# ScalarE's order in a scan step: both halves' exponentials first, then copies, norms and silus

**Profiler page.** How to read it: one execution, slowest core, us unless ns; L and a number is a source line. 1 busy time by engine, 2 the same in 40 slices (tenths; PEclk the granted TensorE clock), 3 DMA queues, 4 the chain that set the end, 5 groups by cost and what they waited for, 6 DMA issues and landing times. The chain is left out here.

```text
span 1177.2 us, 14533 instructions
## 1 busy us (share of the span) xinstructions
PE 861.5 (73%) x4024; PEld 563.0 (48%) x4024; DVE 799.6 (68%) x1741; ACT 637.7 (54%) x1007; POOL 710.9 (60%) x619
## 2 busy tenths in 40 slices
PE   4286786855788998778789977668868798725364
PEld 2032332421346766534557653345767788513254
DVE  5478979886867867677877787995635554656501
ACT  1467374572388889549668864244625364313331
POOL 3697878769866557987847587756106631443133
PEclk9698797986889999888889988678979799756577
DMA  9545434336434666745446555332666465100020
GB/s 283 113 123 127 125 105 123 98 98 178 115 112 119 202 185 192 214 119 149 118 137 177 150 172 184 94 94 81 203 203 200 135 173 168 54 24 12 20 69 27
DMA packets 135377, 155.26 MB, mean 132 GB/s; under 512 B 16070, under 2 KB 85823, under 8 KB 135169
## 3 DMA queue, kind: packets, MB, share of 16 engines
q1 hardware_dynamic: 128208, 138.83, 41.5%
q0 software_dynamic: 7088, 15.51, 4.1%
HBM read 134.35 MB, written 23.25 MB: 134 GB/s over the span
## 5 line engine op out<-in xcount | busy, mean ns | idle before, releaser
L559 POOL TENSOR_TENSOR ring<-chan,ring 128x512 f32<-128x512 f32 x256 | 322.8, 1279 | 167.8 <-DVE ps L1178 89.6
L917 PE MATMUL ps<-ring,consts_s 128*128 128x512 f32 x512 | 299.2, 716 | 83.1 <-POOL ring L567 82.9
L668 ACT ACT_TABLE_LOAD x175 | 224.5, 1283 | 57.4 <-PE ps L957 16.6
L707 ACT ACTIVATE ps<-chan,neg_a 128x512 f32<-128x512 f32 x256 | 175.7, 690 | 135.0 <-DVE ring L1186 66.4
L939 PE MATMUL ps<-xgT,w_s 128*112 128x128 f32 x1104 | 202.8, 310 | 49.1 <-DVE act_s L1305 25.4
L917 PEld LDWEIGHTS ps<-ring,consts_s 128*128 128x128 f32 x512 | 108.6, 228 | 214.3 <-POOL ring L567 110.7
L939 PEld LDWEIGHTS ps<-xgT,w_s 128*112 128x112 f32 x1104 | 168.1, 191 | 73.6 <-issue 31.5
L567 POOL TENSOR_TENSOR ring<-ring 128x512 f32<-128x512 f32 x128 | 164.7, 1287 | 0.4
L940 PE MATMUL ps<-sel,bias_s 72*112 72x128 bf16 x552 | 127.7, 231 | 0.0
L1178 DVE TENSOR_TENSOR_SCAN ring<-ps,carry,ring 128x512 f32<-128x512 f32 x64 | 81.9, 1280 | 65.1 <-ACT ps L707 35.9
L1178 DVE TENSOR_TENSOR_SCAN ring<-ps,ring 128x512 f32<-128x512 f32 x64 | 78.0, 1218 | 47.0 <-ACT ps L707 37.3
(11 more groups left out here) (231 smaller groups left out, 1187.5 us busy)
## 6 DMA issues: line engine op xcount, KB each, us to landing
ring<-bc_scratch SPq DMA_DIRECT2D x128, 512.0 KB, 5.7
w_s<-in_w SPq DMA_DIRECT2D x92, 336.0 KB, 3.8
w_s<-in_w SPq DMA_DIRECT2D x92, 168.0 KB, 4.6
xg<-token_scratch SPq DMA_DIRECT2D x20, 256.0 KB, 5.6
expert_scratch<-yo SPq DMA_DIRECT2D x20, 256.0 KB, 5.8
dispatch_scratch<-ring POOLq DMA_DIRECT2D x1, 2064.0 KB, 10.7
chan<-dispatch_scratch SPq DMA_DIRECT2D x8, 258.0 KB, 2.8
res<-in_x SPq DMA_DIRECT2D x8, 256.0 KB, 13.3
```

The costliest lines, as they stand in the source:

```text
L559: G.tensor_tensor(bx[:, g % UR, :], dtu[:, b % 2, h, :], bc[:, m % BCR, 0, :], ALU.mult)\
L668: S.preload_act_table_set(which)
L707: S.activation(dA[:, h, :], dt[:, b % 2, h, :], ACT.Exp, scale=neg_a[:, h, n:n + 1])\
L917: mm(yacc[:, h, :], ident, hc[:, (b * N + n) % CR, h, :], start=False, stop=(n == N - 1)).then_inc(acc_done, 1)
```

**Starting point.**

| what | value |
|---|---|
| time, median of 3 runs | 1182.13 us (1174.69 to 1183.57) |
| profiled execution, its own time | 1178.96 us |
| its span in the trace | 1177.2 us |
| TensorE (PE) busy | 861.5 us, 73% |
| VectorE (DVE) busy | 799.6 us, 68% |
| GpSimd (POOL) busy | 710.9 us, 60% |
| ScalarE (ACT) busy | 637.7 us, 54% |
| table loads on ScalarE (L668) | 175, 224.5 us |
| exponentials of the scan (L707) | 256, 175.7 us, from 41.8 to 804.9 us |

**Reference program.**

```python
dt = softplus(dt_low @ W_dt + b_dt)              # (4, 1024, 256)
A  = -exp(A_log)                                 # (256, 16)
dA = exp(einsum('bld,dn->bldn', dt, A))          # the decays
dB = einsum('bld,bln->bldn', dt, Bm)
def step(h, e):                                  # over l
    a_t, b_t, u_t, c_t = e
    h = a_t * h + b_t * u_t[..., None]
    return h, einsum('bdn,bn->bd', h, c_t)
...
x = x + mamba(layernorm(x))                      # the scan
x = x + top2_experts(layernorm(x))               # 8 experts, gate is a silu
x = x + decayed_linear_attention(layernorm(x))   # 16 heads
x = x + top1_experts(layernorm(x))               # 8 experts, gelu
```

**Patch.** Only the order of ScalarE's list within a step is changed. `keep_state` and the second half's exponential move to the front. The first half's exponential is issued one step earlier, for the next state, right behind it (`parts_at(t, -1)` gives the state of the next step). All copies, norms, silus and the tanh come behind these. Nothing is added or left out, and the other engines' lists stay as they are.

```diff
             for t in range(STEPS):
+                for b, k in parts_at(t, 1):
+                    if 0 <= k < N:
+                        keep_state(b, k)
                 for b, k in parts_at(t, 0):
+                    if 0 <= k < N:
+                        decays(b, k, 1)
+                for b, k in parts_at(t, -1):
                     if 0 <= k < N:
                         decays(b, k, 0)
                 for b, k in parts_at(t, -SCAN0):
...
                 for i, k in batches_at(t, D_E):
                     experts(i, k)
-                for b, k in parts_at(t, 1):
-                    if 0 <= k < N:
-                        keep_state(b, k)
-                for b, k in parts_at(t, 0):
-                    if 0 <= k < N:
-                        decays(b, k, 1)
                 for b, k in parts_at(t, D_C):
                     attention(b, k)
```

**Forecast.** No engine full; scan steps bound by a loop of waits between ScalarE and VectorE. Of 101.2 us of waits for exponentials about a third, 34 us, was counted as gained: 1182 - 34 = 1148 us, range 1110 to 1182 us.

**Effect.** New time over old: 1.0069, so slower.

| | kernel before | kernel after |
|---|---|---|
| time, median of 9 runs | 1180.53 us (1174.69 to 1183.57) | 1186.55 us (1184.58 to 1191.39) |
| ratio, 95% interval | | 1.0069 (1.0046 to 1.0092) |
| span of the profiled execution | 1177.2 us | 1182.8 us |

What follows compares the result with a forecast made beforehand.

Steps and rivals of the forecast that it cites:

- The step that failed: VectorE's waits before scans for ScalarE's exponentials, 101.2 us in 48 first-half and 16 second-half scans; about a third, 34 us, gained.
- The sum for one expert step: Step with an expert tile: VectorE's 1.78 us beside ScalarE's 1.97 us, so VectorE's 1.45 us idle shrinks to about 0.2 us.
- The way to the other side: ScalarE's copies and silus behind exponentials awaiting first scans: 60.4 us of waits grow 30 us, holding up TensorE; about 1212 us.
- A rival that fell: Follow-up forecast: VectorE's product, waiting for the silu ahead of the first scan, eats the gain; moving it gives 1150 to 1168 us.

**Why the prediction was wrong.**

The prediction was 1148 us in a range of 1110 to 1182 us; measured were 1186.55 us, with a ratio to the kernel before of 1.0069 (1.0046 to 1.0092). The range ended at the time of the kernel before, although the prediction itself gave a chance of 0.35 to no gain beyond 1%.

1. **Main cause of the outcome: ScalarE's copies now stand behind both exponentials, and one of them makes up most of the loss.** With the copies and norms back at the head of the step, and the first half's exponential still a step early, the kernel took 1178.32 us, 0.9995 of the kernel before (0.9969 to 1.0022). With nothing but the copy of the next part's 48 rows put back, 0.58 us of work eight times, the ratio was 1.0012 (0.9983 to 1.0042) against 1.0069. Three engines wait for that copy. TensorE makes the next product only after it; ScalarE's next silu needs that product (ScalarE idled 2.15 us there, 0.27 us before); and SyncE's store of the rows waits for it, with the loads of the next states queued behind.

   How the loss divides between these routes is not settled. With the loads put two steps ahead in SyncE's list, GpSimd's wait for them fell from 52.2 us to none and the ratio to 1.0016 (0.9989 to 1.0042). But in the traces the loss sits in states 24 to 43 of the scan's 128 steps, 95.8 us before and 102.8 us after, and only 3.4 of the 52.2 us fell there; with the loads ahead these states still took 101.1 us, with the one copy ahead 95.8 us. TensorE's clock may have a part too. The two matmuls behind the copy took 2.07 us at 0.50 of the full clock after the change and 1.13 us at 0.99 before it, and no run separates this from the late copy. In all three traced kernels with the copy late they took 2.07 to 2.08 us in both rounds of these states (101.1 to 102.8 us for the states); in three with it early 1.11 to 1.13 us (95.8 to 95.9 us). Of the other two with it early, the one without the experts' silu took 2.08 and 1.13 us (96.7 us), and the kernel before with the loads ahead 1.63 and 1.93 us (100.3 us), although its time was that of the kernel before, 0.9995 of it.

2. **The step that failed: that VectorE's wait for the exponentials was time of the kernel.** The prediction took 101.2 us of such waits, counted a third as gain, for which no row stood, and came to 34 us. The gain was nil: with the first half's exponential a step early and the copies left where they were, the ratio was 0.9995. The waits of that kernel show why: scans waited 83.0 us for exponentials, all at the second half (28.0 us before), and the product of the expert tile 22.8 us for the silu (8.4 us before), together 105.8 us against 109.6 us. VectorE's wait for ScalarE moved from one instruction to the next and did not shrink by more than 3.8 us.

3. **The sum for one expert step was near for VectorE's scans and left out the silu ahead of them.** It found 1.78 us of product and scan beside 1.97 us of table load and second exponential, and so a wait shortened from 1.45 to 0.2 us at the second scan. In two such steps of the kernel after, at 425.8 and 432.7 us, that wait was 0.44 and 0.53 us. But both orders give ScalarE the same list: two table loads of 1.28 us, two exponentials of 0.69 us and a silu of 0.49 us, 4.43 us, before the copies. An order that makes VectorE ready sooner does not make the next silu come sooner. The trace line from which the sum took the product already had it waiting 1.43 us for the silu. In the kernel after, the product waited for the silu 44.8 us in all, in place of 8.4 us.

4. **How much ScalarE counts in the expert steps.** With the silu of these steps replaced by a plain copy, which needs no table load, ScalarE was busy 104.2 us less in a stretch of 466 us, and the last scan product came only 17.8 us sooner. So even less work on ScalarE, not only another order, returns about a sixth there. The other engines in that stretch were busy 381 us (TensorE), 364 us (VectorE) and 329 us (GpSimd) of 466, and the program order ties them step by step; which of them ends each step was not taken apart further.

5. **The way to the other side was named and its size was wrong.** The prediction said that copies and silus behind an exponential that waits for the first scan of its own step could hold up TensorE, and put 30 us on it. ScalarE's wait did grow, by 40.7 us (60.4 to 101.1 us), more than the half that was assumed. The whole lost about 6 us, and not by this wait: with the one copy put back ahead it was still 101.9 us, at a ratio of 1.0012. What counted was which copy stood behind the exponentials, and the prediction named none.

6. **A rival that fell.** VectorE's product for the expert tile stands ahead of the first scan, and one could think that it ate the gain. With the product behind the first scan the kernel took 1188.09 us, ratio 1.0069 (1.004 to 1.0097), as with it ahead.

The Trainium skill bears on the table loads, in "ScalarE: Activation LUTs", "What ACT_TABLE_LOAD costs": it gives about 1283 ns for a load, and the trace agrees, with 175 loads of 1283 ns each. The same section adds a drain of about 1380 ns to every switch. Here the measurement decides against that: a silu ran from 424.96 us for 0.49 us, a load began 0.01 us later at 425.46 us and took 1.28 us, and an exponential followed at 426.76 us, 0.02 us behind it.

**What to carry to other kernels.**

An engine's idle time before an instruction is worth removing only if something waits for the work behind it. Take the wait away in thought, go on along the engine's list, and look for the next place where it would wait for the same partner. When the list of an in-order engine is sorted anew, look first at the short copies that feed other engines: in this kernel a copy of 0.58 us that TensorE, a store and a silu all wait for was worth more in front than 1.4 us of exponentials that arrive early. In the order before, one exponential stood between that copy and the silu that waits for its outcome and filled the time; ScalarE idled 0.27 us there and 2.15 us after, of which about 0.94 us goes with TensorE's lower clock. And a difference of half a percent is decided by the times of many executions; one trace each only says where to look.

**What the runs showed of the hardware.**

A tiny VectorE instruction can last as long as several of GpSimd's. The first Newton step of a norm (a step that refines its reciprocal square root), 128 x 4 elements, usually takes about 0.2 us; in the kernel before, one took 3.50 us, while GpSimd ran three products back to back:

```profile
509.53 2.50 POOL L559 TENSOR_TENSOR ring<-chan,ring 128x512 f32<-128x512 f32 x2
...
510.99 3.50 DVE L1121 SCALAR_TENSOR_TENSOR rt_ffn<-r_ffn 128x4 f32<-128x4 f32 x1
...
511.98 1.26 POOL L567 TENSOR_TENSOR ring<-ring 128x512 f32<-128x512 f32 x1
...
513.20 1.26 POOL L559 TENSOR_TENSOR ring<-chan,ring 128x512 f32<-128x512 f32 x1
```

It ended at 514.49 us, when the third product did (513.20 + 1.26 = 514.46 us). The Trainium skill says in "SBUF — State Buffer", "Summary: rules for kernel authors", that a VectorE instruction with two inputs in SBUF and a GpSimd instruction that reads SBUF block each other, the second to issue waiting for the first to finish. The trace agrees as far as the blocking goes; that it lasted through three products, 3.50 us, is this trace's own. In the two traces all ten of these first Newton steps that took over 1 us ended 0.02 to 0.05 us after a GpSimd instruction did. Both kernels show it (longest 3.51 us before, 3.91 us after), five times each, so nothing here makes it a part of the difference.
